# An attention layer with a residual and a layer norm: three steps of the weights' preparation moved within the first group of graphs

## The chip, the cores and the metric

The kernel runs on one core of a Trainium2 chip. Its time is the device time of one execution in microseconds; before the change it was 2636.72 us as the median of three runs (2635.52 to 2637.37). The core has a matrix engine, TensorE (PE), whose weight loads are shown apart as PEld; VectorE (DVE); ScalarE (ACT); GpSimd (POOL); and SyncE (SP), which here only issues DMAs. Engines work through their own instructions in order and wait for each other at semaphores.

## The reference

There are 128 graphs of 128 nodes with 768 features, 12 heads of 64. Cut to what matters:

```python
q = split_heads(x @ Wq + bq); k = split_heads(x @ Wk + bk); v = split_heads(x @ Wv + bv)
scores = einsum('bhqd,bhkd->bhqk', q, k) / sqrt(64) + beta * adj
scores = where(adj > 0, scores, -9e15)
out = einsum('bhqk,bhkd->bhqd', softmax(scores), v)
return layernorm(x + out)          # over the 768 features, eps 1e-5, no scale and no shift
```

All tensors are float32.

## The kernel before

Four graphs make a group of 512 rows; there are 32 groups. A group goes through six stages, one for each pair of heads. In a stage PE computes one or two tiles of v (128 rows by half the features, 18 matmuls of 384 columns), q of the pair (18 matmuls of 512 columns), the scores of the pair before, from stage 3 on the product of probabilities and v for the pair three before, and then k of the pair. A tile of q, k or v lands in one of four PSUM banks (`proj_ps`), and the tile that uses a bank next waits until it has been read.

Every factor of a matmul is a float32 number that is split into two float16 parts. ACT writes the rounded part (`q_hi`, `k_hi`, `v_hi`, `w_hi`, `pT_hi`), and the rest (`q_lo`, `k_lo`, `w_lo`, ...) is the difference, which DVE or POOL writes. Three products of parts make one product of numbers. Before they are split, the weights are scaled by a power of two that comes from their largest absolute value: DVE takes maxima, cuts them down to powers of two (`w_pow`), writes them on a diagonal (`diag`), PE multiplies a matrix of ones with it (the spread, which gives every partition all values), and DVE reduces that (`w_all`) and makes `w_scale`.

The weights lie in pieces: six for v, and for every pair one for q and one for k. v's pieces share one scale, pair 0's have their own, the other five pairs share a third. So there are three spreads: v's, pair 0's (four values, 512 columns, line 632 of the kernel before) and the others' (line 602). `round_piece` (ACT, line 650) writes `w_hi` of a piece, `split_piece` (DVE, line 769) writes `w_lo`.

All this is done once, before and in the first group, between its other work:

- DVE: splits of v's pieces, the maxima of pair 0, after the spread the splits of pair 0, then stage 0: the rest of v's tiles (`v_rest`, line 952), ten maxima of the other pieces (`weights_scale_others`, line 764), the third spread, some small values that bound the biases (lines 873 to 880), the 13 instructions of `constants`, the splits of pair 1, the mask, and the outputs of q and k (`qk_out`, line 944).
- ACT: pair 1 is rounded in stage 0, and each later pair at the end of the stage before its own.
- `qk_out` writes q or k out of PSUM with scale and bias; ACT rounds it (line 656), POOL subtracts (line 458), and only then can PE compute scores. `mask_scores` (line 972) reads the scores, ACT takes exponentials (line 693), SP moves them through DRAM for a transposition in blocks, DVE turns the blocks (`turn_probs`, line 959), ACT rounds them (line 701) and POOL subtracts (line 472). DVE also transposes the next group's x (`turn_x`, line 801) and splits it with ACT (lines 671 and 805).

The order on every engine is the order in which this code is written; no scheduler changes it. From the second group on a loop runs over two groups a turn, and no weights are prepared there.

Of the kernel before, what the change touches and what calls it, by code (L numbers as in the profile page):

```python
# [38 lines left out]
def resnorm_attention(nc, x, adj, Wq, bq, Wk, bk, Wv, bv, beta, out):  # L39
# [17 lines left out]
    PAIRS = HEADS // 2  # L57
# [53 lines left out]
    START = Group(0, 0, 0)  # L111
# [21 lines left out]
    with ctx:  # L133
# [56 lines left out]
        ones_b = sb("ones_b", [P, P], BF16)  # L190
        diag = sb("diag", [P, 4, P], BF16)
# [323 lines left out]
        def _(pe):  # L515
# [17 lines left out]
            def project_v(i, tile, first):  # L533

                k = V_AT[tile]
                g, v_half = tile
                to = ps_of(i, k)
                pe.wait_ge(proj_free, tiles(i, k, -BANKS))
                cols = slice(2 * D + v_half * VH, 2 * D + (v_half + 1) * VH)
                rows = slice(g * N, (g + 1) * N)  # L540
                for c in range(C):
                    if first and k == 0:
                        pe.wait_ge(w_split, c + 1)
                    hi_x, lo_x = (xT[i.parity][:, e, c, rows] for e in range(2))
                    pe.matmul(to[:, :VH], hi_x, w_hi[:, c, cols], start=c == 0, stop=False)  # L545
                    pe.matmul(to[:, :VH], hi_x, w_lo[:, c, cols], start=False, stop=False)  # L546
                    done = pe.matmul(to[:, :VH], lo_x, w_hi[:, c, cols], start=False, stop=c == C - 1)  # L547
                done.then_inc(proj_ready, 1)
# [42 lines left out]
            def stage(i, hp, first, last):  # L591
                scored, summed = (stage_before(i, hp, n, first) for n in (1, 3))
                if hp == 0:
                    if first:
                        pe.wait_ge(proj_free, FIRST_TILES)
                    else:
                        pe.wait_ge(x_split, x_nth(i, C - 1))
                for tile in V_TILES[hp]:
                    project_v(i, tile, first)
                if hp == 1 and first:  # L600
                    pe.wait_ge(w_step, OTHERS_SCALED - 3)
                    pe.matmul(attn_ps[0][:, :2 * P], ones_b[:, :], diag[:, 0:2, :].rearrange("p a b -> p (a b)"),
                              start=True, stop=True).then_inc(w_spread, 1)
                project(i, hp, 0, first)
                if scored:
                    scores(*scored)
                if hp == 2 and not last:
                    spread_x(i.next())
                if summed:
                    attend(*summed, 0)  # L610
                    attend(*summed, 1)
                project(i, hp, 1, first)
# [5 lines left out]
            for n, tile in enumerate(FIRST_X):  # L618
# [7 lines left out]
                if n >= BANKS:  # L626
# [1 line left out]
                transpose_x(proj_ps[n % BANKS], *tile)  # L628
            pe.wait_ge(w_step, V_SCALED - 3)
            pe.matmul(score_ps[0][:, :P], ones_b[:, :], diag[:, 1, :], start=True, stop=True).then_inc(w_spread, 1)  # L630
            pe.wait_ge(w_step, PAIR_0_SCALED - 3)
            pe.matmul(score_ps[1][:, :], ones_b[:, :], diag[:, :, :].rearrange("p a b -> p (a b)"),
                      start=True, stop=True).then_inc(w_spread, 1)
            each_group(pe, group)
            scores(END, PAIRS - 1)
            for hp in range(PAIRS - 3, PAIRS):
# [4 lines left out]
        def _(act):  # L641
# [68 lines left out]
            def stage(i, hp, first, last):  # L710
                scored, turned = (stage_before(i, hp, n, first) for n in (1, 2))
                for tile in V_TILES[hp]:
                    v_rounded(i, tile)
                if hp == 0 and first:
                    round_piece(W_Q, 1)
                    round_piece(W_K, 1)
                if hp == 3 and first:

                    act.wait_ge(w_split, C + 8)
                if not last:  # L720
                    for c in X_CHUNKS[hp]:
                        x_chunk_rounded(i.next(), c)
                if hp == 3 and not first:
                    stds(i.before(), range(GB), 0)

                    act.activation(eps_exp[:, :], eps[:, :], ACT.Exp)
                qk_rounded(i, hp, 0)
                if scored:
                    for half in range(2):
                        exps(*scored, half)  # L730
                if turned:
                    for half in range(2):
                        pT_hi_of(*turned, half)
                qk_rounded(i, hp, 1)
                if first and 1 <= hp < PAIRS - 1:
                    round_piece(W_Q, hp + 1)
                    round_piece(W_K, hp + 1)

            def group(i, first=False, last=False):
                for hp in range(PAIRS):  # L740
# [20 lines left out]
        def _(dve):  # L761
# [99 lines left out]
            def weights_scale_others():  # L861

                for n in range(1, C):
                    for w in (W_Q, W_K):
                        done = piece_max(w_max[:, w - 1, n:n + 1], w, n)
                done.then_inc(w_step, 1)
                dve.wait_ge(w_step, 16)
                dve.tensor_reduce(w_top[:, 5:7], w_max[:, :, 1:], AX.X, ALU.max).then_inc(w_step, 1)
                power_of(17, slice(5, 7), range(2))
                scales_of(20, 3, slice(5, 7), attn_ps[0][:, :2 * P])  # L870
                dve.wait_ge(w_step, 23)

                dve.tensor_tensor(qk_least[:, :], qk_scales()[:, 0, :], qk_scales()[:, 1, :],
                                  ALU.min).then_inc(w_step, 1)
                dve.wait_ge(w_step, 24)
                dve.reciprocal(qk_part[:, :, :], qk_scales()).then_inc(w_step, 1)
                dve.scalar_tensor_tensor(b_room[:, :], w_all[:, 3:5], ROOM, qk_least[:, :], ALU.mult,
                                         ALU.mult).then_inc(w_step, 1)
                dve.wait_ge(w_step, 26)
                dve.tensor_tensor(qk_more[:, :, :], qk_part[:, :, :],  # L880
                                  qk_least[:, :].unsqueeze(1).broadcast_to([P, 2, 2]), ALU.mult).then_inc(w_step, 1)
                dve.wait_ge(w_step, 27)
# [135 lines left out]
            def stage(i, hp, first, last):  # L1018
# [9 lines left out]
                        constants(i.next())  # L1028
                if hp == 0 and first:
                    weights_scale_others()  # L1030
                    constants(START)
                    split_piece(W_Q, 1)
                    split_piece(W_K, 1)
                if hp == 0:
                    make_mask(i)
                if hp == 1 and not last:
# [18 lines left out]
                if scored:  # L1055
                    mask_scores(*scored, 0)
                    mask_scores(*scored, 1)
                if hp == 2 and first:
                    dve.wait_ge(x_spread, 2)
                    x_scale_of(i.next())  # L1060
# [3 lines left out]
                if turned:  # L1064
                    turn_probs(*turned)
                qk_out(i, hp, 1)
                if first and 1 <= hp < PAIRS - 1:
                    split_piece(W_Q, hp + 1)
                    split_piece(W_K, hp + 1)

            def group(i, first=False, last=False):
                for hp in range(PAIRS):
# [58 lines left out]
```

## Time and profile before

| | before |
|---|---|
| median of three runs | 2636.72 us |
| the profiled execution | 2634.95 us |
| its span, first to last instruction | 2633.1 us |
| PE busy | 2565.5 us, 97% |
| DVE busy | 2063.8 us, 78% |
| ACT busy | 1375.0 us, 52% |
| POOL busy | 1378.6 us, 52% |

The span is that of one execution taken by the hardware profiler. A busy time counts instructions that run, with the ends of matmuls modelled; registers, semaphores and the issuing of DMAs are not counted. Where an engine was idle, the profile names what it was waiting for. All times in the views are microseconds from the start of the span unless marked ns.

### The profile page before, as it was taken

Reading aid. Unit: us, or ns where it says so; the run is one execution under the profiler, and the core shown is the slowest. Engines: PE = TensorE matmul, PEld = TensorE weight load, DVE = VectorE, ACT = ScalarE, POOL = GpSimd, SP = SyncE. Lnnn points to the kernel's source line nnn. Section 1 sums busy time; section 2 is a strip of 40 time slices with the busy share of each in tenths; the row PEclk is TensorE's granted clock in tenths of the full one; section 3 lists DMA queues with packets and bytes.
Section 4 is the critical chain, followed back from the end, with each engine's and each line's share of the span. In section 5 each row is a group of like instructions: output and inputs, shape, how many; then the busy total and the mean of one; then the engine's idle time right before and its main releaser. Section 6 shows DMA issues by size and latency. Waiting matters only on the chain.

```text
span 2633.1 us, 63180 instructions
## 1 busy us (share of the span) xinstructions
PE 2565.5 (97%) x20795; PEld 1388.6 (53%) x20795; DVE 2063.8 (78%) x6463; ACT 1375.0 (52%) x3284; POOL 1378.6 (52%) x1296
## 2 busy tenths in 40 slices
PE   4999999999999999999999999999999999999995
PEld 2455555555555555555555555555555555555553
DVE  7877787877787877787877788777878777778765
ACT  2555455555455555455555555554555554555553
POOL 1455554555554555545555445555545555545554
PEclk7999999999999999999999999999999999999997
DMA  7435555445554455554455554455554455544533
GB/s 194 97 109 153 156 154 142 114 139 157 157 157 128 122 145 157 155 148 131 121 151 154 155 147 120 128 153 156 154 145 115 135 157 157 157 123 121 151 129 113
DMA packets 583174, 372.23 MB, mean 141 GB/s; under 512 B 400288, under 2 KB 524192, under 8 KB 582880
## 3 DMA queue, kind: packets, MB, share of 16 engines
q1 hardware_dynamic: 582704, 367.87, 50.2%
q8 instruction: 190, 3.11, 0.5%
q14 instruction: 104, 0.85, 0.1%
q0 software_dynamic: 176, 0.40, 0.1%
HBM read 217.19 MB, written 150.99 MB: 140 GB/s over the span
## 4 chain that ended last, share of the span: by engine, by line
PE 95%; DVE 3%; ACT 1%; DMA 0%; issue 0%; POOL 0%; SPq 0%; DVEq 0%; POOLq 0%; ACTq 0%
PE proj_ps L527 19%; PE proj_ps L529 19%; PE proj_ps L528 19%; PE proj_ps L545 9%; PE proj_ps L546 9%; PE proj_ps L547 9%; PE score_ps L560 6%; PE attn_ps L586 2%; PE attn_ps L588 2%; PE attn_ps L587 2%; DVE w_lo L769 0%; DVE w_max L764 0%; ACT w_raw L693 0%; DVE w_raw L972 0%; DMA x_in<-in_x_dram 0%
## 5 line engine op out<-in xcount | busy, mean ns | idle before, releaser
L458 POOL TENSOR_TENSOR q_lo<-qk,q_hi 128x512 f16<-128x512 f32 x192 | 221.9, 1156 | 752.1 <-ACT q_hi L656 752.1
L472 POOL TENSOR_TENSOR w_raw<-w_raw 128x512 f16<-128x512 f32 x384 | 436.1, 1157 | 211.5 <-ACT w_raw L701 211.5
L693 ACT ACTIVATE w_raw<-w_raw,lifted 128x128 f32<-128x128 f32 x1536 | 490.7, 390 | 12.4
L972 DVE CUSTOM_DVE_ANT_0 w_raw<-score_ps,mask,s_back 128x128 f32<-128x128 f32 x1536 | 431.5, 346 | 44.5 <-PE score_ps L560 41.1
L656 ACT ACTIVATE q_hi<-qk 128x512 f16<-128x512 f32 x192 | 121.0, 630 | 641.7 <-DVE qk L944 641.7
L527 PE MATMUL proj_ps<-xT_even,w_hi 128*128 128x512 f16 x1152 | 438.2, 380 | 10.0 <-DVE w_lo L769 10.0
L529 PE MATMUL proj_ps<-xT_even,w_lo 128*128 128x512 f16 x1152 | 438.1, 380 | 0.0
L528 PE MATMUL proj_ps<-xT_even,w_hi 128*128 128x512 f16 x1152 | 437.7, 380 | 0.0
L527 PE MATMUL proj_ps<-w_raw,w_hi 128*128 128x512 f16 x1152 | 436.7, 379 | 0.0
L529 PE MATMUL proj_ps<-w_raw,w_lo 128*128 128x512 f16 x1152 | 436.6, 379 | 0.0
L528 PE MATMUL proj_ps<-w_raw,w_hi 128*128 128x512 f16 x1152 | 436.5, 379 | 0.0
L952 DVE SCALAR_TENSOR_TENSOR v_lo<-proj_ps,v_hi 128x384 f16<-128x384 f32 x256 | 142.1, 555 | 334.1 <-ACT v_hi L663 334.1
L701 ACT ACTIVATE w_raw<-w_raw 128x512 f16<-128x512 f32 x384 | 220.6, 621 | 127.8 <-DVE w_raw L959 127.8
L545 PE MATMUL proj_ps<-w_hi,xT_even 128*128 128x384 f16 x768 | 251.0, 327 | 0.0
L546 PE MATMUL proj_ps<-w_lo,xT_even 128*128 128x384 f16 x768 | 250.9, 327 | 0.0
L547 PE MATMUL proj_ps<-w_hi,xT_even 128*128 128x384 f16 x768 | 250.8, 327 | 0.0
L545 PE MATMUL proj_ps<-w_hi,w_raw 128*128 128x384 f16 x768 | 250.4, 326 | 0.0
L546 PE MATMUL proj_ps<-w_lo,w_raw 128*128 128x384 f16 x768 | 250.4, 326 | 0.0
L547 PE MATMUL proj_ps<-w_hi,w_raw 128*128 128x384 f16 x768 | 250.4, 326 | 0.0
L663 ACT ACTIVATE v_hi<-proj_ps 128x384 f16<-128x384 f32 x256 | 124.5, 486 | 239.9 <-PE proj_ps L547 239.8
L959 DVE STREAM_TRANSPOSE w_raw<-w_raw 128x1024 f32<-128x1024 f32 x192 | 236.9, 1234 | 0.7 <-DMA w_raw<-p_moved 0.6
L944 DVE TENSOR_SCALAR qk<-proj_ps,qk_down,bq_by 128x512 f32<-128x512 f32 x192 | 155.0, 807 | 91.1 <-PE proj_ps L529 91.1
(121 smaller groups left out, 5262.2 us busy)
## 6 DMA issues: line engine op xcount, KB each, us to landing
p_moved<-w_raw SPq DMA_DIRECT2D x768, 128.0 KB, 2.3
w_raw<-p_moved SPq DMA_DIRECT2D x192, 512.0 KB, 3.3
x_in<-in_x_dram SPq DMA_DIRECT2D x128, 384.0 KB, 6.2
y_even<-in_x_dram SPq DMA_DIRECT2D x16, 1536.0 KB, 9.2
w_raw<-in_x_dram SPq DMA_DIRECT2D x16, 1536.0 KB, 8.2
out_dram<-y_even SPq DMA_DIRECT2D x16, 1536.0 KB, 7.0
out_dram<-w_raw SPq DMA_DIRECT2D x15, 1536.0 KB, 8.3
adj_in<-in_adj_dram SPq DMA_DIRECT2D x32, 256.0 KB, 3.5
```

The costliest lines, as they stand in the source:

```text
L458: pool.tensor_tensor(lo[:, hp % 2, :], qk32[:, is_k, :], hi[:, hp % 2, :], ALU.subtract).then_inc(qk_ready, 1)
L472: pool.tensor_tensor(lo, p_turned[:, :, half, :, :], hi, ALU.subtract).then_inc(pT_split, 1)
L527: pe.matmul(to[:, :], hi, hi_x[:, c, :], start=c == 0, stop=False)
L528: pe.matmul(to[:, :], hi, lo_x[:, c, :], start=False, stop=False)
L529: done = pe.matmul(to[:, :], w_lo[:, c, at:at + P], hi_x[:, c, :], start=False, stop=c == C - 1)
L545: pe.matmul(to[:, :VH], hi_x, w_hi[:, c, cols], start=c == 0, stop=False)
L546: pe.matmul(to[:, :VH], hi_x, w_lo[:, c, cols], start=False, stop=False)
L547: done = pe.matmul(to[:, :VH], lo_x, w_hi[:, c, cols], start=False, stop=c == C - 1)
L693: done = act.activation(probs[:, :, half, g, :], probs[:, :, half, g, :], ACT.Exp, bias=lifted[:, at:at + 1], scale=-1.0)
L701: act.activation(pT_hi[:, half, :, :].rearrange("p g (j b) -> p j g b", b=BLOCK), p_turned[:, :, half, :, :], ACT.Copy).then_inc(pT_rounde ...
L959: dve.transpose(p_turned.rearrange("p j h g b -> p (j h g b)"), p_mixed.rearrange("p j h g b -> p (j h g b)")).then_inc(p_is_turned, 1)
L972: done = dve.tensor_tensor_reduce(probs[:, :, half, g, :], score_ps[half][:, rows].rearrange("p (j b) -> p j b", b=BLOCK), mask[:, i.parit ...
```

## The change

It touches the first group alone. The spread of pair 0's powers moves on PE from ahead of the groups to behind v's first two tiles. On DVE the splits of pair 1 move ahead of the small values and of `constants`; for that the small values become a function of their own, `weights_room`. The splits of pairs 2 to 5 move on DVE from behind k's output to behind the masking of scores, and their rounding on ACT from the end of the stage to behind the rounding of v's tiles. The engines' instructions stay the same in number and kind.

```diff
@@ PE, stage
                 for tile in V_TILES[hp]:
                     project_v(i, tile, first)
+                if hp == 0 and first:
+                    pe.wait_ge(w_step, PAIR_0_SCALED - 3)
+                    pe.matmul(score_ps[1][:, :], ones_b[:, :], diag[:, :, :].rearrange("p a b -> p (a b)"),
+                              start=True, stop=True).then_inc(w_spread, 1)
@@ PE, ahead of the groups
             pe.matmul(score_ps[0][:, :P], ones_b[:, :], diag[:, 1, :], start=True, stop=True).then_inc(w_spread, 1)
-            pe.wait_ge(w_step, PAIR_0_SCALED - 3)
-            pe.matmul(score_ps[1][:, :], ones_b[:, :], diag[:, :, :].rearrange("p a b -> p (a b)"),
-                      start=True, stop=True).then_inc(w_spread, 1)
@@ ACT, stage
-                if hp == 0 and first:
-                    round_piece(W_Q, 1)
-                    round_piece(W_K, 1)
+                if hp < PAIRS - 1 and first:
+                    round_piece(W_Q, hp + 1)
+                    round_piece(W_K, hp + 1)
...
                 qk_rounded(i, hp, 1)
-                if first and 1 <= hp < PAIRS - 1:
-                    round_piece(W_Q, hp + 1)
-                    round_piece(W_K, hp + 1)
@@ DVE, weights_scale_others
                 scales_of(20, 3, slice(5, 7), attn_ps[0][:, :2 * P])
+
+            def weights_room():
+
                 dve.wait_ge(w_step, 23)
@@ DVE, stage
                 if hp == 0 and first:
                     weights_scale_others()
-                    constants(START)
                     split_piece(W_Q, 1)
                     split_piece(W_K, 1)
+                    weights_room()
+                    constants(START)
...
                     mask_scores(*scored, 1)
+                if first and 1 <= hp < PAIRS - 1:
+                    split_piece(W_Q, hp + 1)
+                    split_piece(W_K, hp + 1)
...
                 qk_out(i, hp, 1)
-                if first and 1 <= hp < PAIRS - 1:
-                    split_piece(W_Q, hp + 1)
-                    split_piece(W_K, hp + 1)
```

PE around the start of the first group, before. The matmul into `score_ps` with 512 columns is the spread of pair 0, those of lines 545 to 547 are v's tiles, line 527 begins q of pair 0:

```order
L568 MATMUL proj_ps<-ident,x_in 128x128 x12
L630 MATMUL score_ps<-diag,ones_b 128x128
L632 MATMUL score_ps<-diag,ones_b 128x512
L545 MATMUL proj_ps<-w_hi,xT_even 128x384
L546 MATMUL proj_ps<-w_lo,xT_even 128x384
...
L547 MATMUL proj_ps<-w_hi,xT_even 128x384
L527 MATMUL proj_ps<-xT_even,w_hi 128x512
```

PE at the same place, after:

```order
L568 MATMUL proj_ps<-ident,x_in 128x128 x12
L634 MATMUL score_ps<-diag,ones_b 128x128
L545 MATMUL proj_ps<-w_hi,xT_even 128x384
L546 MATMUL proj_ps<-w_lo,xT_even 128x384
...
L547 MATMUL proj_ps<-w_hi,xT_even 128x384
L602 MATMUL score_ps<-diag,ones_b 128x512
L527 MATMUL proj_ps<-xT_even,w_hi 128x512
```

The spread stood ahead of the 36 matmuls of two tiles and now stands behind them, directly ahead of q.

DVE in stage 0, before. `w_scale` is the others' scale, `qk_least` to `qk_more` the small values, `qk_room` to `s_back` the constants, `w_lo` pair 1's splits, and `closed` begins the mask:

```order
L839 TENSOR_SCALAR w_scale<-w_inv 128x2
L873 TENSOR_TENSOR qk_least<-w_scale 128x2
...
L880 TENSOR_TENSOR qk_more<-qk_part,qk_least 128x4
L892 TENSOR_SCALAR qk_room<-b_room,x_scale 128x2
...
L921 RECIPROCAL s_back<-s_minus 128x1
L769 SCALAR_TENSOR_TENSOR w_lo<-w_raw,w_scale,w_hi 128x6x128 x2
L928 TENSOR_SCALAR closed<-adj_in,closed_by 128x512
```

DVE at the same place, after:

```order
L837 TENSOR_SCALAR w_scale<-w_inv 128x2
L767 SCALAR_TENSOR_TENSOR w_lo<-w_raw,w_scale,w_hi 128x6x128 x2
L874 TENSOR_TENSOR qk_least<-w_scale 128x2
...
L881 TENSOR_TENSOR qk_more<-qk_part,qk_least 128x4
L893 TENSOR_SCALAR qk_room<-b_room,x_scale 128x2
...
L922 RECIPROCAL s_back<-s_minus 128x1
L929 TENSOR_SCALAR closed<-adj_in,closed_by 128x512
```

The two splits have passed 17 small instructions and follow the scale directly.

DVE from the end of stage 1 on, before. The `negmax` row ends the masking, `qk` is k's output, `w_lo` the splits of pair 2, and stage 2 begins with `v_lo`:

```order
L972 ISA w_raw,negmax<-score_ps,mask,s_back 128x4x32
L972 ISA negmax 128x1
L944 TENSOR_SCALAR qk<-proj_ps,qk_down,bk_by 128x512
L769 SCALAR_TENSOR_TENSOR w_lo<-w_raw,w_scale,w_hi 128x6x128 x2
L952 SCALAR_TENSOR_TENSOR v_lo<-proj_ps,v_hi 128x384
L801 STREAM_TRANSPOSE x_turned<-x_in 128x512 x4
```

DVE at the same place, after:

```order
L973 ISA w_raw,negmax<-score_ps,mask,s_back 128x4x32
L973 ISA negmax 128x1
L767 SCALAR_TENSOR_TENSOR w_lo<-w_raw,w_scale,w_hi 128x6x128 x2
L945 TENSOR_SCALAR qk<-proj_ps,qk_down,bk_by 128x512
L953 SCALAR_TENSOR_TENSOR v_lo<-proj_ps,v_hi 128x384
L799 STREAM_TRANSPOSE x_turned<-x_in 128x512 x4
```

The splits and k's output have changed places; stages 2 to 4 do the same for the pairs that follow, with the turning of probabilities between the splits and k's output.

## Rows read from the trace of the kernel before

**Rows 1.** The page: busy time of PE; the costliest group of POOL.

```profile
PE 2565.5 (97%) x20795; PEld 1388.6 (53%) x20795; DVE 2063.8 (78%) x6463; ACT 1375.0 (52%) x3284; POOL 1378.6 (52%) x1296
...
L458 POOL TENSOR_TENSOR q_lo<-qk,q_hi 128x512 f16<-128x512 f32 x192 | 221.9, 1156 | 752.1 <-ACT q_hi L656 752.1
```

**Rows 2.** Busy time in stretches: from:to, length, engines, granted clock, DMA share, GB/s.

```profile
27.00:35.00 8.00, 0.15 (x1) 0.15 (x2) 7.69 (x16) 3.19 (x4) 0.00 (x0) 0.50 1.19 290
42.30:52.99 10.69, 10.69 (x55) 5.19 (x53) 9.83 (x16) 0.49 (x1) 0.00 (x0) 1.00 0.43 68
58.20:61.50 3.30, 3.30 (x9) 1.22 (x8) 3.26 (x6) 0.85 (x2) 0.16 (x1) 0.50 0.13 38
150.00:311.00 161.00, 161.00 (x1348) 87.77 (x1348) 127.67 (x404) 85.66 (x205) 87.17 (x81) 1.00 0.51 142
```

**Rows 3.** PE in order of time: start, us, instruction [idle before <-releaser].

```profile
34.85 0.61 PE L632 MATMUL score_ps<-diag,ones_b 128*128 128x512 bf16 x1 [10.48 <-DVE diag L828]
...
57.74 0.39 PE L527 MATMUL proj_ps<-xT_even,w_hi 128*128 128x512 f16 x1 [4.17 <-DVE w_lo L769]
...
63.76 0.23 PE L560 MATMUL score_ps<-k_hi,q_hi 64*128 64x128 f16 x2 [0.27 <-POOL k_lo L458]
...
74.76 0.39 PE L527 MATMUL proj_ps<-xT_even,w_hi 128*128 128x512 f16 x1 [3.23 <-DVE w_lo L769]
...
89.64 0.39 PE L527 MATMUL proj_ps<-xT_even,w_hi 128*128 128x512 f16 x1 [1.38 <-DVE w_lo L769]
```

**Rows 4.** The chain that ended last, in order of time: start, us, what.

```profile
107.34 0.78 PE score_ps L560 x24
```

**Rows 5.** DVE in order of time, to the end of stage 0.

```profile
26.09 5.66 DVE L769 SCALAR_TENSOR_TENSOR w_lo<-w_raw,w_scale,w_hi 128x768 f16<-128x768 f32 x6 [1.00 <-ACT w_hi L650]
...
37.61 1.95 DVE L769 SCALAR_TENSOR_TENSOR w_lo<-w_raw,w_scale,w_hi 128x768 f16<-128x768 f32 x2 [1.00 <-ACT w_hi L650]
...
43.50 8.68 DVE L764 TENSOR_REDUCE w_max<-w_raw 128x1 f32<-128x768 f32 x10
...
53.61 0.42 DVE L834 TENSOR_REDUCE w_all<-attn_ps 128x2 f32<-128x256 f32 x1 [0.38 <-PE attn_ps L602]
...
56.69 1.93 DVE L769 SCALAR_TENSOR_TENSOR w_lo<-w_raw,w_scale,w_hi 128x768 f16<-128x768 f32 x2
...
59.72 0.81 DVE L944 TENSOR_SCALAR qk<-proj_ps,qk_down,bq_by 128x512 f32<-128x512 f32 x1
```

**Rows 6.** DVE in order of time, stages 1 to 4.

```profile
70.01 0.80 DVE L944 TENSOR_SCALAR qk<-proj_ps,qk_down,bk_by 128x512 f32<-128x512 f32 x1
73.51 3.67 DVE L769 SCALAR_TENSOR_TENSOR w_lo<-w_raw,w_scale,w_hi 128x768 f16<-128x768 f32 x2 [2.71 <-ACT w_hi L650]
...
77.57 2.47 DVE L801 STREAM_TRANSPOSE x_turned<-x_in 128x512 f32<-128x512 f32 x4
80.62 0.81 DVE L944 TENSOR_SCALAR qk<-proj_ps,qk_down,bq_by 128x512 f32<-128x512 f32 x1 [0.58 <-PE proj_ps L529]
...
85.50 0.77 DVE L944 TENSOR_SCALAR qk<-proj_ps,qk_down,bk_by 128x512 f32<-128x512 f32 x1
...
93.81 0.81 DVE L944 TENSOR_SCALAR qk<-proj_ps,qk_down,bq_by 128x512 f32<-128x512 f32 x1
...
99.33 0.78 DVE L944 TENSOR_SCALAR qk<-proj_ps,qk_down,bk_by 128x512 f32<-128x512 f32 x1
...
106.07 1.36 DVE L805 SCALAR_TENSOR_TENSOR w_raw<-x_turned,x_scale,w_raw 128x512 f16<-128x512 f32 x2
```

**Rows 7.** ACT in order of time, stages 1 to 4.

```profile
72.04 0.61 ACT L656 ACTIVATE k_hi<-qk 128x512 f16<-128x512 f32 x1
...
99.43 1.15 ACT L701 ACTIVATE w_raw<-w_raw 128x512 f16<-128x512 f32 x2 [0.35 <-DVE w_raw L959]
...
103.03 1.32 ACT L671 ACTIVATE w_raw<-x_turned,x_scale 128x512 f16<-128x512 f32 x2
```

**Rows 8.** POOL in order of time, beside the splits of pair 2.

```profile
73.85 5.00 POOL L452 TENSOR_TENSOR y_even<-y_even,bv_all 128x768 f32<-128x768 f32 x2
```

## The prediction

> **What bounds the kernel now.** I read the page's busy times first, then the table of stretches, then the idle times of TensorE (PE) and the order in time of VectorE (DVE), ScalarE (ACT) and GpSimd (POOL) in the first 110 us. PE is busy 97% of the span [rows 1], and from 150 us on it is busy in 161.00 of 161 us at the full clock [rows 2]: behind the first group nothing but PE's own work counts. What can be saved is idle or slow PE time in the first group. There it stands still before v's first tile until 34.85, then 4.17, 3.23 and 1.38 us for w_lo, the split of the weights [rows 3]; the last such wait ends before the scores of pair 3, which start at 107.34 [rows 4]. PE also runs at the lower of its two levels (1.2 of 2.4 GHz, granted clock 0.50) from 27 to 35 and from 58.2 to 61.5 [rows 2]. After 107.34 there is no wait in either kernel, so I compute when the scores of pair 3 start and carry the difference to the end. I write Q0, K0, Q1, ... for the projections of q and k of a pair. From 42.30 to 52.99 PE does two of them and one v tile without a gap at full clock [rows 2]; their columns (512 and 384 wide, 18 matmuls each) stand 4 to 4 to 3, so a q or k tile takes 3.9 us and a v tile 2.9.
>
> **v's tiles ahead of the spread.** The six splits of v's weights run from 26.09 to 31.75, 0.94 each [rows 5]. The first v tile waits for them chunk by chunk, so it starts at 27.1 where it now stands behind the spread at 34.85. One chunk is a sixth of a tile: 0.49 us at full clock, 0.97 at the lower, about the pace of the splits. After 57.74 PE was back at full clock some 3.8 us after it restarted [rows 2, 3], so I let it be there by 31. The last chunk is at 31.8 to 32.3, the second tile ends at 35.2, and the spread, 0.61 at the lower level [rows 3], takes some 0.4. It ends at 35.6, where it ended at 35.46: DVE loses 0.1. PE's instructions are the same ones, so this moves 7 us of v work into idle time; what it is worth is what the next waits leave of it.
>
> **DVE in stage 0.** DVE splits pair 0 from 37.61 to 39.56 and begins the ten maxima of the other weights at 43.50 [rows 5]. Between lie two v_lo of 0.47 and 3 us of waiting for v's tiles. With the tiles done the maxima begin at 39.65 + 0.95 = 40.6, which is 2.9 earlier, and the powers of the others are ready at 50.3. PE must be there to spread them. Q0 starts once its weights are split, 38.8, after 3.2 us of waiting. Waits of 4.17 and 3.23 were followed by a stretch at the lower clock, one of 1.38 was not [rows 2, 3]. The nearest is 3.23, so I count a fall: 3.4 us at the lower level lose 1.7. Q0, K0 and the third v tile then end at 38.8 + 7.8 + 2.9 + 1.7 = 51.2. The spread is 0.9 late, and w_all moves from 53.61 [rows 5] to 51.6: 2.0 gained (2.9 without the fall).
>
> **Pair 1's splits ahead of room and constants.** Before, ACT rounds pair 1 while DVE computes both; the two splits begin at 56.69 and Q1 at 57.74 [rows 3, 5]. Now DVE stands idle for ACT's first piece, 1.0 us as before pair 0's splits [rows 5], and Q1 starts at 51.6 + 0.9 + 1.0 + 1.0 = 54.5. The list ahead of the first q output, from w_all at 53.61 to 59.72, grows from 6.1 to 7.1 us by that idle time. So that output comes at 58.8, only 0.95 earlier. Q1 has, after 3 us of waiting, a slow stretch as before and ends at 60.1. Next on PE are the scores of pair 0, which need k's output and move from 63.76 [rows 3] to 62.8. Of Q1's 3.2 us nothing is kept: a wait of 2.7 stands in its place.
>
> **Later splits ahead of k.** On ACT the rounding of pair 2 now stands ahead of q and the exponentials; on DVE the two splits follow the masking, ahead of k's output. The masking of pair 0 ends at 70.01 - 0.95 = 69.05 [rows 6]. What leaves: the wait of 2.71 for the rounding, and the splits' 3.67, now 1.95 as for pair 0 [rows 5, 6]. What comes: k's output starts 1.95 later behind its masking, at 71.0, and DVE then waits for v_hi. ACT makes v_hi behind k_hi (0.61 [rows 7]), so v_lo starts 0.8 + 0.5 + 0.5 = 1.9 behind the start of k's output. The next pieces are v_lo 0.47 and four turns 2.47 [rows 6], to 75.8. PE, counting one more slow stretch after the 2.7, has K1 from 63.6 to 69.2, the v tile to 72.1 and Q2 to 76.0. So q's output of pair 2 is at 76.1 (80.62 [rows 6]).
> From there the time from q's to k's output is 85.50 - 80.62 = 4.9 in stage 2 and 99.33 - 93.81 = 5.5 in stage 3 [rows 6], each longer by the 1.95 of the splits. From k's output of pair 2 to q's of pair 3 ACT sets the pace. At the end of stage 3 it starts rounding the turned probabilities 0.1 behind k's output (99.43) and, in stage 4, x's chunks at 103.03, having done k_hi, the weights and v_hi between [rows 7]. The same instructions in another order take the same 3.6. With 0.75 from ACT's first chunk to DVE's first x rest and 1.4 for the two [rows 6] that is 5.85, for 8.31 before. So: k of pair 2 at 82.9, q of pair 3 at 88.8, k of pair 3 at 96.2. The scores of pair 3 wait for the turned probabilities and k_lo on POOL: 0.1, 0.7 and three subtractions of some 1.16 [rows 1], 4.2 in all: 100.4. Q4 is done at 99.6. The gain is 107.3 - 100.4 = 6.9 us.
> The splits cost DVE nothing new, being moved only; their cover is that PE has other work. If it had none, each pair would cost 1.95.
>
> **The sum.** The profiled execution took 2634.95 us, 1.85 more than its span of 2633.1, and the median is 2636.72, 1.77 above it. 2634.95 - 6.9 = 2628.05, and with the 1.77, 2629.8 as a median. Unknown prices: the clock, from no fall (gain 8.1) to one that holds on v's tiles (below); and POOL beside the splits, from 0 to 3.67 - 1.95 = 1.7 a pair [rows 5, 6]. I take 0, the nearest rows being pair 0's, with POOL idle: at the new place POOL has finished q's subtraction and k's is yet to come.
> The two slow splits of pair 2 ran from 73.51 while POOL filled y from 73.85 on, 5.00 us for two instructions [rows 6, 8]. The Trainium skill (SBUF — State Buffer, "Who interferes with whom") says that a VectorE instruction with two SBUF inputs and a GpSimd one that reads SBUF exclude each other, the later one waiting out the whole of the earlier. The rows agree. By the rule the new place costs nothing while POOL is idle, and the rest of one POOL instruction where it is not; the sum stays 6.9 by the first and falls as in rival 3 by the second.
>
> **The rivals.**
> 1. The clock does not fall in the new waits. For it: they are a little shorter than 3.23 and lie elsewhere. Then w_all is at 50.7, Q2 waits for nothing, and PE and DVE reach the scores of pair 3 at 99.25: gain 8.1, 2628.6. Chance 0.22.
> 2. PE stays at 1.2 GHz on both v tiles, because it works on them in bits between 27 and 32. The second tile ends at 32.8 + 5.8 = 38.6, the spread is 3.4 later than I say, and all behind it: gain 3.5, 2633.2. Against it: at the lower level the bits leave hardly a gap. Chance 0.10.
> 3. POOL and the splits collide in three stages at 1.7 each, k is 5.2 later in sum, gain 1.7, 2635.0. Chance 0.07.
> 4. DVE's waits for v_hi and PE's of about 1 us before the scores of pairs 2 and 3 do not arise, since ACT is earlier: gain some 10.2, 2626.5. Chance 0.06.
> 5. Slower: PE now waits several times for 1 to 3 us where it waited twice for over 3, and the clock stays down between the waits. Each us at the lower level loses 0.5; near the end of the first group only 1.1 us of waiting can absorb it. From 2 x (8.1 + 1.1) = 18 us at the lower level the gain is gone. At 24 us, seven stretches of 3.4, the loss is 12.0 - 1.1 - 8.1 = 2.8: 2639.5. The rows show 3.4 at a time, with PE full clock between, so 0.05.
>
> **How the numbers follow.** My forecast, 2629.8, has 0.50. Some 0.2% (5.3 us) is what a measurement of this kernel tells from no change, so 2631.4 is the border. Faster are nearly all of the forecast, rivals 1 and 4: 0.76. Within 0.2% are rivals 2 and 3 and a forecast that loses 1.6 more: 0.19. Slower is rival 5: 0.05. The range 2626.3 to 2633.3 holds the forecast, rivals 1, 2 and 4.
>
> **What would show it.** In the profile after: v matmuls from 27.1, the 512-column spread near 35.2, the ten maxima from 40.6, w_all near 51.6 (50.7 without a fall), DVE idle 1 us before pair 1's splits, Q1 at 54.5 and a PE wait of some 2.7 before the first scores, k's output of pair 1 behind its splits near 71, pairs of splits of 1.95, scores of pair 3 at 100.4, PE without a wait from there. I am wrong if the maxima start later than 41.5, if the splits of pairs 2 to 4 take over 3 us, if the clock is at 0.50 for longer than three stretches of 3.4 us behind 35, or if PE waits again behind 110 us.

## The result, and the profile after

The changed kernel takes 2627.32 us (median of 8 runs, 2626.1 to 2628.94), the kernel before 2636.28 (median of 8, 2634.61 to 2637.52): 9.0 us less, ratio 0.9967 with a 95% interval of 0.9957 to 0.9977. The profiled executions stand at 2627.27 and 2634.95, 7.7 apart. The head of the page after:

```profile
span 2625.4 us, 63180 instructions
...
PE 2566.8 (98%) x20795; PEld 1389.3 (53%) x20795; DVE 2059.9 (78%) x6463; ACT 1374.6 (52%) x3284; POOL 1374.9 (52%) x1296
```

PE is busy 1.3 us longer than before [rows 1] in a span that is 7.7 us shorter: what has gone is idle time. The waits that remain on PE in the first group, in order of time (start, us, instruction, idle time before it and who ended it):

```profile
27.11 0.48 PE L545 MATMUL proj_ps<-w_hi,xT_even 128*128 128x384 f16 x1 [2.88 <-DVE w_lo L767]
...
38.70 0.61 PE L527 MATMUL proj_ps<-xT_even,w_hi 128*128 128x512 f16 x1 [3.23 <-DVE w_lo L767]
...
53.95 0.39 PE L527 MATMUL proj_ps<-xT_even,w_hi 128*128 128x512 f16 x1 [2.94 <-DVE w_lo L767]
...
62.38 0.29 PE L560 MATMUL score_ps<-k_hi,q_hi 64*128 64x128 f16 x2 [2.68 <-POOL k_lo L458]
...
99.66 0.23 PE L560 MATMUL score_ps<-k_hi,q_hi 64*128 64x128 f16 x2 [0.34 <-POOL k_lo L458]
```

v's tiles start at 27.11 instead of behind 34.85, Q1 at 53.95 instead of 57.74, and the waits for w_lo in the later pairs are gone [rows 3]. The wait for Q1's weights has shrunk from 4.17 to 2.94, and a new one of 2.68 stands before the scores of pair 0. The scores of pair 3 start at 99.66. Before, the chain has them at 107.34 [rows 4], and PE's own row has the first of them a little ahead of that:

```profile
107.28 0.23 PE L560 MATMUL score_ps<-k_hi,q_hi 64*128 64x128 f16 x2
```

That is 7.6 us of the 7.7 between the spans. From there on the two traces run alike.

Busy time in stretches (columns as in [rows 2]):

```profile
27.00:31.20 4.20, 4.09 (x13) 1.71 (x14) 4.20 (x5) 3.04 (x4) 0.00 (x0) 0.50 1.20 290
31.20:35.10 3.90, 3.90 (x25) 2.17 (x23) 3.35 (x11) 0.00 (x0) 0.00 (x0) 1.00 1.20 291
38.70:41.50 2.80, 2.80 (x7) 1.03 (x8) 2.80 (x5) 0.47 (x2) 0.00 (x0) 0.51 1.11 175
41.60:51.00 9.40, 9.40 (x49) 4.56 (x47) 8.42 (x14) 0.00 (x0) 0.00 (x0) 1.00 0.47 74
...
55.04:58.41 3.37, 3.37 (x10) 1.17 (x9) 3.12 (x19) 0.00 (x0) 0.00 (x0) 0.51 0.00 0
62.38:65.40 3.02, 3.02 (x29) 1.78 (x29) 2.92 (x5) 0.17 (x1) 3.02 (x2) 0.51 0.00 0
...
150.00:311.00 161.00, 161.00 (x1309) 87.08 (x1308) 126.59 (x401) 85.59 (x206) 87.30 (x83) 1.00 0.51 143
```

PE works on v at the lower level (1.2 of 2.4 GHz) up to 31.2, then at full clock. After the wait of 3.23 us the clock is down again for seven matmuls of Q0, behind the one of 2.94 for eight of Q1, and behind the one of 2.68 for the scores of pair 0 and the first four matmuls of K1. From 150 us on PE is busy all the time, as before.

DVE in order of time, the rows that answer to [rows 5] and [rows 6]:

```profile
35.51 0.69 DVE L832 TENSOR_REDUCE w_all<-score_ps 128x4 f32<-128x512 f32 x1 [0.85 <-PE score_ps L602]
...
37.62 1.95 DVE L767 SCALAR_TENSOR_TENSOR w_lo<-w_raw,w_scale,w_hi 128x768 f16<-128x768 f32 x2 [1.00 <-ACT w_hi L651]
39.49 1.01 DVE L953 SCALAR_TENSOR_TENSOR v_lo<-proj_ps,v_hi 128x384 f16<-128x384 f32 x2
40.42 8.68 DVE L762 TENSOR_REDUCE w_max<-w_raw 128x1 f32<-128x768 f32 x10
...
51.05 0.42 DVE L832 TENSOR_REDUCE w_all<-attn_ps 128x2 f32<-128x256 f32 x1 [0.89 <-PE attn_ps L606]
...
52.88 1.95 DVE L767 SCALAR_TENSOR_TENSOR w_lo<-w_raw,w_scale,w_hi 128x768 f16<-128x768 f32 x2 [1.00 <-ACT w_hi L651]
...
58.34 0.81 DVE L945 TENSOR_SCALAR qk<-proj_ps,qk_down,bq_by 128x512 f32<-128x512 f32 x1
...
68.62 1.94 DVE L767 SCALAR_TENSOR_TENSOR w_lo<-w_raw,w_scale,w_hi 128x768 f16<-128x768 f32 x2
70.48 0.80 DVE L945 TENSOR_SCALAR qk<-proj_ps,qk_down,bk_by 128x512 f32<-128x512 f32 x1
72.36 0.56 DVE L953 SCALAR_TENSOR_TENSOR v_lo<-proj_ps,v_hi 128x384 f16<-128x384 f32 x1 [1.07 <-ACT v_hi L664]
...
75.51 0.81 DVE L945 TENSOR_SCALAR qk<-proj_ps,qk_down,bq_by 128x512 f32<-128x512 f32 x1 [0.20 <-PE proj_ps L529]
...
82.25 0.77 DVE L945 TENSOR_SCALAR qk<-proj_ps,qk_down,bk_by 128x512 f32<-128x512 f32 x1
...
88.03 0.81 DVE L945 TENSOR_SCALAR qk<-proj_ps,qk_down,bq_by 128x512 f32<-128x512 f32 x1
...
95.16 0.77 DVE L945 TENSOR_SCALAR qk<-proj_ps,qk_down,bk_by 128x512 f32<-128x512 f32 x1
```

Four things are to be seen. The two v_lo follow the splits at once, so the ten maxima begin 3.1 us earlier (40.42 for 43.50). Ahead of pair 1's splits DVE stands 1.00 us idle. The first q output has moved by only 59.72 - 58.34 = 1.4 us. And every pair of splits now takes 1.94 or 1.95, where that of pair 2 took 3.67 and those of the pairs behind it 3.1, as this row of the kernel before has it for pair 3:

```profile
88.31 3.10 DVE L769 SCALAR_TENSOR_TENSOR w_lo<-w_raw,w_scale,w_hi 128x768 f16<-128x768 f32 x2 [2.04 <-ACT w_hi L650]
```

### The profile page after: what moved, and what is told of

The parts are those of the page before. It is cut to its first block, busy times and chain, and to the rows that moved or that the text cites. A ratio compares the mean times of both kernels' runs of the same rounds, so it can differ in the third digit from the quotient of the medians.

```text
span 2625.4 us, 63180 instructions
## 1 busy us (share of the span) xinstructions
PE 2566.8 (98%) x20795; PEld 1389.3 (53%) x20795; DVE 2059.9 (78%) x6463; ACT 1374.6 (52%) x3284; POOL 1374.9 (52%) x1296
## 4 chain that ended last, share of the span: by engine, by line
PE 96%; DVE 2%; ACT 1%; DMA 0%; POOL 0%; issue 0%; SPq 0%; DVEq 0%; POOLq 0%; ACTq 0%
PE proj_ps L527 19%; PE proj_ps L529 19%; PE proj_ps L528 19%; PE proj_ps L545 9%; PE proj_ps L547 9%; PE proj_ps L546 9%; PE score_ps L560 6%; PE attn_ps L586 2%; PE attn_ps L588 2%; PE attn_ps L587 2%; DVE w_lo L767 0%; DVE w_raw L973 0%; DMA x_in<-in_x_dram 0%; POOL w_raw L472 0%; DVE v_max L762 0%
```

## The experiments

There were twelve runs, of ten new kernels; e9 repeats the changed kernel and e11 repeats e4. Each ran in turn with the kernel before, whose median was 2635.53 (e1 to e4), 2635.72 (e5 to e8) and 2635.83 us (e9 to e12). The intervals of the ratios reach 2.4 to 3.6 us to either side, so medians that lie 1 us apart are not told apart by one run. The preparation of the weights waits for the first DMAs, and in the traces it starts up to 1.2 us apart. So where I compare times in two traces I take off the difference of the starts of v's spread, PE's first matmul of the weights' preparation (24.08 before, 23.94 after). By that measure 0.14 of the 7.6 us above is only an earlier start.

### One part of the change at a time

e1 has the spread moved and nothing else:

```diff
@@ PE, stage (and taken out ahead of the groups)
+                if hp == 0 and first:
+                    pe.wait_ge(w_step, PAIR_0_SCALED - 3)
+                    pe.matmul(score_ps[1][:, :], ones_b[:, :], diag[:, :, :].rearrange("p a b -> p (a b)"),
+                              start=True, stop=True).then_inc(w_spread, 1)
```

> Only the spread of pair 0 is moved behind v's tiles. My theory (DVE's chain sets when the scores of pair 3 start): the ten maxima start near 40.4 instead of 43.50, w_all comes at 51.05 as in the changed kernel, and all behind it follows by 2.5 us: scores of pair 3 at 104.8, gain 2.5 us, since PE keeps waiting for the same splits. Rival (work moved into PE's idle time counts): the two v tiles start 7.7 us earlier, gain about 7 us.

Measured: 2633.36 us (11 runs), 2.2 less, ratio 0.9991 (0.9982 to 1.0). The interval ends at no change at all, but the 7 us by which v's tiles start earlier lie far outside it, and the 2.5 of DVE's chain inside. The profiled execution was the slowest of its eleven, 2635.5, and has hardly a gain: the scores of pair 3 start at 107.83, less 0.70 for the later start 107.13, and not at the 104.8 forecast. There Q0 ran slowly for 14 matmuls, and DVE waited for PE's spread with the maxima long done; Q1 and the q of pair 3 ran slowly too.

```profile
39.53 0.61 PE L527 MATMUL proj_ps<-xT_even,w_hi 128*128 128x512 f16 x1 [3.44 <-DVE w_lo L770]
```

```profile
53.40 0.42 DVE L835 TENSOR_REDUCE w_all<-attn_ps 128x2 f32<-128x256 f32 x1 [2.41 <-PE attn_ps L606]
```

e2 has pair 1's splits moved and nothing else:

```diff
@@ DVE, stage 0
                     weights_scale_others()
-                    constants(START)
                     split_piece(W_Q, 1)
                     split_piece(W_K, 1)
+                    weights_room()
+                    constants(START)
```

> Only pair 1's splits are moved ahead of the small values and constants. My theory: the ten maxima stay at 43.5; Q1 starts 1.2 us earlier (56.5 instead of 57.74), but DVE stands 1.0 us idle for ACT's rounding, q's and k's first outputs come 1.0 later, and with them the scores: scores of pair 3 at 108.4, slower by 1.0 us. Rival (what counts is how early PE gets its weights): faster by 1.2 us.

Measured: 2636.35 us (11 runs), 0.8 more, ratio 1.0003 (0.9994 to 1.0012). By itself that does not tell a loss from nothing, nor does the interval, which reaches to 1.6 us faster, exclude the gain of 1.2. The trace speaks against it: Q1 starts at 56.97, and then PE stands before the scores of pair 0:

```profile
65.40 0.23 PE L560 MATMUL score_ps<-k_hi,q_hi 64*128 64x128 f16 x2 [1.62 <-POOL k_lo L458]
```

They start at 65.40, 63.76 before [rows 3]. Of these 1.6 us 0.5 had arisen ahead of the move (w_all at 54.07 for 53.61), the rest is near the 1.0 forecast.

e3 has the later pairs' splits and rounding moved and nothing else:

```diff
@@ DVE, stage (taken out behind k's output; on ACT the rounding goes behind v's rounding)
                     mask_scores(*scored, 1)
+                if first and 1 <= hp < PAIRS - 1:
+                    split_piece(W_Q, hp + 1)
+                    split_piece(W_K, hp + 1)
```

> Only the splits of pairs 2 to 5 and their rounding are moved. My theory: nothing changes up to the masking of pair 0 that ends at 70.0; from there to the scores of pair 3 it takes the 31.0 us of the changed kernel, so they start at 101.0 instead of 107.3: gain 6.3 us, the largest of the three. Rival (the k outputs delayed by 1.9 us each eat the PE waits saved): PE saves the waits of 3.23 and 1.38 and one slow stretch of 1.6, but loses 1.9 twice: gain about 2.4 us.

Measured: 2629.27 us (9 runs), 6.3 less, ratio 0.9976 (0.9966 to 0.9986); the rival's 2.4 is excluded. In the trace the scores of pair 3 start at 101.55. This part carries most of the change, and the two splits follow the masking and take 1.93:

```profile
71.06 1.93 DVE L766 SCALAR_TENSOR_TENSOR w_lo<-w_raw,w_scale,w_hi 128x768 f16<-128x768 f32 x2
```

In this part two savings come together: the waits for ACT's rounding (2.71 and 2.04 before the splits of pairs 2 and 3) and the shorter splits (3.67 and 3.10 for 1.94). No run has the one without the other.

The medians of the parts add to -2.2 + 0.8 - 6.3 = -7.7, beside -9.0 for the whole and -8.4 when it was measured again (e9); with three uncertain medians that is no contradiction, and no proof of a sum either.

### The change without pair 1's move

```diff
@@ against the changed kernel: DVE, stage 0
+                    constants(START)
                     split_piece(W_Q, 1)
                     split_piece(W_K, 1)
-                    weights_room()
-                    constants(START)
```

> The changed kernel with pair 1's splits put back behind the constants. My theory: w_all at 51.05 and q's first output at 51.05 + 6.1 = 57.2 instead of 58.34, scores of pair 0 at 61.2 instead of 62.38; everything behind follows: scores of pair 3 at 98.4, gain over the kernel before 8.9 us, that is 1.2 more than the whole change. Rival (the early splits of pair 1 are part of the gain): Q1 starts at 55.2 instead of 53.95 and the gain falls to about 6.5 us.

Measured: 2625.80 us (5 runs), 9.7 less than before, ratio 0.9962 (0.9948 to 0.9975). In the trace, of its slowest run (2627.85), the scores of pair 3 start at 100.19 - 0.74 = 99.45 and not at 98.4: Q0 had 14 slow matmuls and w_all came late. Since the changed kernel itself had run in another session, both ran once more beside each other:

> The changed kernel once more, on the same chip as e10 to e12. Expected: some 9.0 us under the kernel before as median, its runs 2 to 3 us apart, since the length of the slow stretch in Q0 varies from run to run.

> The kernel of e4 once more, beside the changed kernel on the same chip. Theory as before: 1.0 us faster than e9. Rival: no difference.

Measured: 2627.46 for the changed kernel (6 runs, 2626.58 to 2628.04; ratio 0.9968) and 2625.94 for the one without pair 1's move (5 runs, 2625.36 to 2627.64; ratio 0.9962). The difference, 1.5 us, is of the size expected, and points the same way as e4; the intervals of the ratios overlap, so the medians alone don't prove it. Two things of my expectation for e9 did not come: the changed kernel was 8.4 us under the kernel before and not 9.0, and its runs lay 1.5 apart, not 2 to 3. The next experiments take out what blurs the comparison.

### The clock in the waits

e5 is the changed kernel with matmuls in PE's waits that nobody reads, into a bank that is free until stage 3:

```diff
+            def fill(n):
+                for _ in range(n):
+                    pe.matmul(attn_ps[1][:, :], w_hi[:, 0, 2 * D:2 * D + P], xT_even[:, 0, 0, :],
+                              start=True, stop=True)
...
+                    fill(11)     # stage 0, behind pair 0's spread, ahead of Q0
+                    fill(9)      # stage 1, behind the others' spread, ahead of Q1
+                    fill(12)     # stage 1, ahead of the scores of pair 0
```

> The changed kernel with matmuls that nobody reads put into PE's three waits (11 of 512 columns before Q0, 9 before Q1, 12 before the scores of pair 0), so that the clock finds no idle stretch. My theory: no stretch at 1.2 GHz after 35 us, w_all at 50.6 instead of 51.05, scores of pair 0 at 61.9 and in 0.78 instead of 1.46 us, scores of pair 3 at 99.0: 0.7 us faster than the changed kernel, a gain of 8.4 to 9.5 over the kernel before, and less spread among its runs. Rival (the clock falls whatever PE does in the waits, or the fillers delay Q0): same as the changed kernel or up to 1.5 us slower.

Measured: 2626.65 us (5 runs, 2626.47 to 2627.39), 9.1 less than before, ratio 0.9966 (0.9952 to 0.9979). w_all and the first scores come at 50.60 and 61.92 (0.75 taken off for the later start), as expected. Q0 to Q1 now run at full clock throughout:

```profile
38.70:42.10 3.40, 2.59 (x12) 1.19 (x13) 3.40 (x6) 1.28 (x3) 0.00 (x0) 1.00 0.86 136
42.10:45.50 3.40, 3.40 (x17) 1.57 (x16) 3.40 (x5) 0.00 (x0) 0.00 (x0) 1.00 0.99 152
53.00:60.00 7.00, 6.00 (x29) 2.66 (x28) 6.54 (x23) 1.50 (x3) 0.00 (x0) 1.00 0.01 3
```

and the scores of pair 3 start at 99.41, which less 0.75 for the later start is 98.7: 1.0 earlier than in the changed kernel's first trace, and where its second trace (e9) has them without fillers, 98.95 - 0.34 = 98.6. In the medians the fillers make no difference that can be told (ratio 0.9966 for 0.9967). The runs of e5 lie 0.9 us apart, those of the changed kernel 2.8 (eight runs) and 1.5 (e9, six). That the fillers narrow them is not shown: the runs of e6, which has none, lie 0.9 apart too, and those of e10 and e12, which have them, 1.4 and 1.6.

How the clock behaves without them differs from run to run. These are the stretches at the start of Q0, once in e4 and once in the repeated changed kernel, both after a wait of 3.44 us:

```profile
39.43:45.28 5.85, 5.85 (x14) 2.09 (x15) 5.85 (x8) 0.48 (x2) 0.00 (x0) 0.51 0.89 140
```

```profile
39.03:42.00 2.97, 2.96 (x14) 1.39 (x15) 2.97 (x5) 0.48 (x2) 0.00 (x0) 1.00 1.13 177
```

Fourteen slow matmuls in the one, none in the other, seven in the first trace of the changed kernel after 3.23 us. Of the seven traces in which Q0 follows such a wait without fillers, e9 alone has none; the others have 7, 8, 8, 9, 14 and 14. Q1 was slow for 8 to 13 matmuls in every trace without fillers ahead of it, whether the wait was 2.94 or 4.17 us. The length of the wait alone does not decide: in e1 the q of pair 2 had no slow matmul after 2.88 us, and the q of pair 3 had eight after 2.13.

```profile
74.56 0.39 PE L527 MATMUL proj_ps<-xT_even,w_hi 128*128 128x512 f16 x1 [2.88 <-DVE w_lo L770]
...
88.50 0.39 PE L527 MATMUL proj_ps<-xT_even,w_hi 128*128 128x512 f16 x1 [2.13 <-DVE w_lo L770]
```

e10 asks for the worth of pair 1's move with the clock held up: e5 without that move, fillers of 11 ahead of Q0 and 12 ahead of Q1, none ahead of the scores.

```diff
@@ against e5: DVE, stage 0
+                    constants(START)
                     split_piece(W_Q, 1)
                     split_piece(W_K, 1)
-                    weights_room()
-                    constants(START)
```

> The changed kernel without pair 1's move (as e4), with unread matmuls in the waits before Q0 (11) and before Q1 (12), so that the clock does not hide what the move is worth. My theory: q's first output comes 1.06 us earlier than in e5 and everything behind follows: scores of pair 3 at 98.4 where e5 had 99.4 (both starting 0.7 us late), gain 1.0 us over e5, 10.1 over the kernel before. Rival (pair 1's move is worth nothing or something): the time of e5, gain 9.1 or less.

Measured: 2626.20 us (5 runs), ratio 0.9962 (0.9949 to 0.9976), 9.6 less than before. v's spread stands at 24.14 here and at 24.69 in e5, so in the trace the scores of pair 3 start 99.41 - 0.55 - 97.64 = 1.2 us earlier than there:

```profile
97.64 0.23 PE L560 MATMUL score_ps<-k_hi,q_hi 64*128 64x128 f16 x2 [0.54 <-POOL k_lo L458]
```

The medians, 2626.20 and 2626.65, lie 0.45 apart, between my forecast (1.0) and the rival (nothing). The traces allow a comparison in which neither the start nor the clock in Q0 counts: from w_all of the third spread to the scores of pair 3. In e9, then in e11:

```profile
50.88 0.42 DVE L832 TENSOR_REDUCE w_all<-attn_ps 128x2 f32<-128x256 f32 x1 [0.38 <-PE attn_ps L606]
...
98.95 0.23 PE L560 MATMUL score_ps<-k_hi,q_hi 64*128 64x128 f16 x2 [0.54 <-POOL k_lo L458]
```

```profile
52.24 0.42 DVE L832 TENSOR_REDUCE w_all<-attn_ps 128x2 f32<-128x256 f32 x1 [1.18 <-PE attn_ps L606]
...
99.12 0.23 PE L560 MATMUL score_ps<-k_hi,q_hi 64*128 64x128 f16 x2 [0.53 <-POOL k_lo L458]
```

| splits of pair 1 | later splits | from w_all to the scores of pair 3, us |
|---|---|---|
| behind the constants | behind k | 53.67 (before) |
| ahead of them | behind k | 54.73 (e2) |
| behind the constants | ahead of k | 46.90 (e3), 46.92 (e4), 46.88 (e11), 46.88 (e10) |
| ahead of them | ahead of k | 48.07 (e9), 48.06 (e5), 48.61 (the changed kernel's first trace) |

So pair 1's move costs 1.1 to 1.2 us with the later splits at either place, and the later splits' move gives 6.7 to 6.8. The first trace has 0.5 more because the scores of pair 0 and K1 ran slowly in it. The spread's move acts ahead of w_all, and the clock in Q0 decides what is left of it: w_all stands at 53.61 before and, starts taken off, at 51.2 and 50.7 in the two traces of the changed kernel.

### Towards a faster kernel

e6 splits q's piece of pair 1 behind the constants and k's behind the first outputs:

```diff
@@ against e4: DVE
                     constants(START)
                     split_piece(W_Q, 1)
-                    split_piece(W_K, 1)
...
                 qk_out(i, hp, 1)
+                if hp == 0 and first:
+                    split_piece(W_K, 1)
```

> The changed kernel without the early splits of pair 1: q's piece is split behind the constants, k's piece only behind the first outputs of q and k. My theory: q's first output at 56.2, the scores of pair 0 at the end of Q1 at 60.8, but the masking of pair 0 ends at 67.4, since the k split has only moved behind: scores of pair 3 at 98.4, the same gain of 8.9 as without pair 1's move. Rival (the scores of pair 0 set the pace, DVE has room): scores of pair 3 at 97.8 or earlier, gain 9.5 or more.

Measured: 2626.24 us, 9.5 less than before, ratio 0.9962 (0.9949 to 0.9976). The scores of pair 3 start at 98.84 - 0.59 = 98.25, near the 98.4 of my theory, but in part by luck, as w_all came 0.5 us later than that theory had it. From w_all to the scores it is 46.66 us, 0.2 less than in e4, e10 and e11: most of the split has only been moved along DVE's chain, and the rival's 0.6 did not come. The median cannot choose between 8.9 and 9.5.

e7 also lets DVE turn x ahead of v's rest and ACT round x's chunks ahead of the weights:

```diff
@@ DVE, stage
+                turns_first = first and 2 <= hp <= 4
+                if turns_first:
+                    for c in X_TURNS[hp]:
+                        turn_x(i.next(), c)
                 for tile in V_TILES[hp]:
                     v_rest(i, tile)
@@ ACT, stage
-                if hp < PAIRS - 1 and first:
+                if hp < 3 and first:
...
                         x_chunk_rounded(i.next(), c)
+                if 3 <= hp < PAIRS - 1 and first:
+                    round_piece(W_Q, hp + 1)
+                    round_piece(W_K, hp + 1)
```

> As e6, and in stages 2 to 4 of the first group DVE turns x ahead of v's rest, and ACT rounds x's chunks ahead of the weights. My theory: DVE's waits for v_hi (1.07, 1.42, 1.42) and for the chunks (1.08 twice) go, DVE's chain becomes some 4 us shorter and PE, which then works without a wait from 60.8 on, sets the pace: scores of pair 3 at 96.2, gain 11.1 over the kernel before. Rival (something else on that chain, the moved probabilities or POOL, ends last): no more than the 8.9 of e6.

Measured: 2625.22 us, 10.5 less than before, ratio 0.996 (0.9946 to 0.9973). More than the 8.9 of e6's forecast, but the scores of pair 3 start at 99.23 - 1.11 = 98.1 in the profiled execution, not at 96.2; it was one of the slowest of its five (2626.96), with nine slow matmuls each in Q0 and Q1. From w_all it is 46.24 us, 0.4 less than in e6. The wait for the chunks is gone, that for v_hi is only shortened, from 1.42 to 0.80:

```profile
83.96 0.56 DVE L953 SCALAR_TENSOR_TENSOR v_lo<-proj_ps,v_hi 128x384 f16<-128x384 f32 x1 [0.80 <-ACT v_hi L664]
```

e8 adds the fillers ahead of Q0 to e7, e12 those ahead of Q1 too:

```diff
+                    fill(11)     # e8 and e12: behind pair 0's spread, ahead of Q0
+                    fill(12)     # e12 alone: behind the others' spread, ahead of Q1
```

> As e7, with the 11 unread matmuls in PE's wait before Q0. My theory: w_all comes 0.4 to 2.0 us earlier, depending on how long the slow stretch after that wait would have been, and all follows: gain 11.5 to 13. Rival: no difference from e7.

> The kernel of e8 with 12 more unread matmuls in PE's wait before Q1. PE is the engine that sets the pace there from Q1 on: Q1 takes 3.9 instead of 6.2 us, the scores of pair 0 then wait for k and start at 60.6 instead of 61.7, and all behind follows: 1.1 us faster than e8, gain 11.6 over the kernel before. Rival (DVE's chain takes over as the bound): 0.3 us or less.

Measured: e8 2625.17 us (2624.66 to 2625.26), ratio 0.9958 (0.9945 to 0.9972), 10.6 less than before; e12 2625.03 us (2624.82 to 2626.38), ratio 0.9959 (0.9945 to 0.9973), 10.8 less. The scores of pair 3 start at 97.67 and 97.56, both 97.3 with the start taken off. For e8 I had expected a gain of 11.5 to 13. Its trace has w_all and the scores 0.9 and 0.8 us earlier than e7's, but the medians of the two are 0.05 apart, so that expectation failed too. In e12 PE does reach the scores of pair 0 half a microsecond earlier, but waits there, and again before those of pair 2:

```profile
61.22 0.23 PE L560 MATMUL score_ps<-k_hi,q_hi 64*128 64x128 f16 x2 [1.71 <-POOL k_lo L458]
...
85.06 0.23 PE L560 MATMUL score_ps<-k_hi,q_hi 64*128 64x128 f16 x2 [0.56 <-POOL k_lo L458]
```

So my expectation for e12 was wrong and the rival right: behind Q1 the chain DVE, ACT, POOL is the bound again. e7, e8 and e12 have the lowest medians here, some 2 us under the changed kernel, but are not told apart from each other, nor from e4.

## Why the prediction was right, and where it was not

- **v's tiles and the spread.** Forecast: v from 27.1, spread near 35.2, its reading hardly later. Measured 27.11 and w_all at 35.51.
- **DVE in stage 0.** Forecast: maxima from 40.6 (40.42), w_all at 51.6 or, without a fall of the clock, 50.7. Measured 51.05 in the first trace and 50.88 less 0.34 in the repeated one.
- **Pair 1's move.** Forecast: 1.0 us idle, a first q output only 0.95 earlier, and a wait of 2.7 before the scores. Measured 1.00, 1.4 and 2.68. The part costs time: 1.1 to 1.2 us from w_all to the scores of pair 3 in the traces, 1.5 in the medians of e9 and e11, 0.5 in those of e5 and e10.
- **Later pairs.** Forecast for k of pairs 1 to 3 and q of pair 3: 71.0, 82.9, 96.2 and 88.8. Measured 70.48, 82.25, 95.16 and 88.03, each early by what w_all had gained and a little more. e3 showed this part alone to be worth 6.3 in the median and 6.8 in the trace behind w_all. Pairs of splits take 1.94, for POOL is idle beside them: its q subtraction of pair 1 runs from 67.27 to 68.42 and the splits start at 68.62.

```profile
67.27 1.15 POOL L458 TENSOR_TENSOR q_lo<-qk,q_hi 128x512 f16<-128x512 f32 x1 [1.51 <-ACT q_hi L657]
```

  The Trainium skill (SBUF — State Buffer, "Who interferes with whom") says that such a split and a POOL instruction that reads SBUF block each other for the whole of the earlier one. The trace agrees: with 0.2 us between them nothing was lost, where in the kernel before the two that overlapped took 1.7 us more. Rival 3 fell with it. The cost comes back where they meet: in e12 a q subtraction on POOL from 75.52 to 76.70 runs into the splits that start at 76.11, and these take 2.33.

```profile
76.11 2.33 DVE L777 SCALAR_TENSOR_TENSOR w_lo<-w_raw,w_scale,w_hi 128x768 f16<-128x768 f32 x2
```
- **What missed: the size, 6.9 for 9.0 us.** Of the 2.5 us between 2629.8 and 2627.32, 0.8 lie in the trace: I had the scores of pair 3 move by 6.9 us, the spans and the profiled executions differ by 7.7. Of this, 0.55 was there at w_all (51.05 for 51.6): 0.14 is the earlier start, and 0.36 is the clock, since I priced the slow stretch in Q0 at 1.7 us and it cost 1.34 (seven matmuls in 2.85 us that take 1.51 at full clock). Behind w_all the steps came out a few tenths long or short and 0.2 short in sum. The price was one figure for something that varies: after 3.23 and 3.44 us of waiting Q0 had from none to fourteen slow matmuls, and fourteen cost 2.8. The case of rival 1 for Q0, a clock that stays up, occurred in one trace of seven (e9); with Q1 slow all the same, the scores of pair 3 came there 8.5 us earlier than before, forecast 8.1. The other 1.7 us lie in the step from trace to median: I added the 1.77 by which the median of three runs stood above the profiled execution before. That execution lay below seven of the eight runs of its kernel, while the one after stands at its median, 0.05 below it. What made it fast I can't say; its granted clock was 0.988 as in the trace after. How large the gain is stays open by about half a microsecond: 9.0 in the first measurement, 8.4 in the second.
- **Rivals 2, 4 and 5.** The clock rose on v's tiles at 31.2, so rival 2 fell. DVE waited 1.07 and 1.42 for v_hi, so rival 4 fell, though of PE's waits before the scores of pairs 2 and 3 only 0.34 was left. Taking some of DVE's waits away (e7) brought 0.4 us in the trace behind w_all and 1.0 in the medians, which is within their noise. No run came near rival 5; the longest slow stretch seen behind 35 us was 5.9 us.

## What to carry to other kernels

Where a start-up chain hangs on one engine, ask of every move what it does to that engine's list, not how much earlier the matrix engine begins: 7 us of matmuls moved into idle time were worth 2.2 in the medians, and a move that gave PE its weights 1.2 us earlier cost 1.2. Moving an instruction from behind a wait on another engine to a place where its input is long there, and POOL is idle beside it, was worth the most. A profiled execution is one draw from a kernel's runs: the gap between it and a median of three carries the noise of both, and here that was the larger part of the miss. Where a clock or a start varies between runs, compare traces from an event behind it; that told 1.2 us apart which the medians did not.

## What the runs showed of the hardware

After a wait of PE of 3.23 or 3.44 us the granted clock was, in the same place of the program, down for no time, for 2.85 or for up to 5.9 us in different runs, and waits of 2.88 and 2.13 in one run were followed by no slow matmul and by eight. With matmuls that nobody reads in most of the wait it stayed up in every tile behind such a wait (Q0 in e5, e8, e10 and e12, Q1 in e5, e10 and e12). These cost no time that the medians show (2626.65 for 2627.32 and 2627.46); all of them ended before the wait did.
